# Attention with relative bias on one core: adds shared by VectorE and GpSimd, five bias tables a head kept by parity

## The diff under test

Of the twelve steps of a group, VectorE adds steps 6, 8 and 10 into `acc_d` (two additions) and GpSimd the other nine into `acc_p` (eight additions); GpSimd then adds the two into `acc` (`merge`). The additions of VectorE stand behind the second `max_unit` of batch 5, and of batch 0 of the next group. The nine blocks of the bias tables hold only five different ones, by the difference of the column blocks; these are kept, twice, for heads of even and odd number, and ScalarE builds the five for the next head with two columns in each of 40 batches (80 columns a head, before 144). The loop over heads is unrolled by two, so that the parity is a constant. `acc_d` takes the place of `hots_in`. The core of the diff:

```diff
-BIAS_BUILDS = {0: ((7, 0), 4, 1), 1: ((9, 0), 3, 1), 2: ((0, 0), 4, 0)}
-BIAS_USED = {0: 8, 1: 10, 2: 0}
-BIAS_COLS = NCB * CB
+BIAS_ORDER = (2, 1, 0, 3, 4)
+BIAS_AT, BIAS_PER = (1, 0), 2
-ADDS = NP - 1
+DVE_STEPS = (6, 8, 10)
+POOL_STEPS = tuple(s for s in range(NP) if s not in DVE_STEPS)
+DVE_ADDS, POOL_ADDS = len(DVE_STEPS) - 1, len(POOL_STEPS) - 1
-    for cb, (at, per, ahead) in BIAS_BUILDS.items():
-        n = (gg * NK + k - at[0] * NK - at[1]) * per
-        for i in range(max(n, 0), min(n + per, BIAS_COLS) if n >= 0 else 0):
-            yield cb, i // CB, i % CB, ahead
+    n = (gg * NK + k - BIAS_AT[0] * NK - BIAS_AT[1]) * BIAS_PER
+    for i in range(n, n + BIAS_PER):
+        if 0 <= i < ND * CB:
+            yield BIAS_ORDER[i // CB], i % CB
-def adds_through(s):
-    return max(s, 1)
+def adds_through(steps, s):
+    return max(steps.index(s), 1)
+def steps_before(steps, s):
+    return [n for n in steps if n < s]
...
-            hots_in = sb("hots_in", [128, 2, GQ], F32, two)
+            acc_d = sb("acc_d", [128, 2, GQ], F32, two)
-            col_t = sb("col_t", [128, NCB, NCB, CB], F32, two)
+            col_t = sb("col_t", [128, ND, CB], F32, two)
...
-            head(0, True, False)
-            with eng.Fori(1, HEADS - 1) as h:
-                head(h, False, False)
-            head(HEADS - 1, False, True)
+            head(0, 0, True, False)
+            with eng.Fori(0, HEADS // 2 - 1) as i:
+                head(2 * i + 1, 1, False, False)
+                head(2 * i + 2, 0, False, False)
+            head(HEADS - 1, 1, False, True)
...
 # SyncE, inside head
-                    if gg == 4 and not last:
-                        sp.wait_ge(bias_ready, NCB * BIAS_COLS * (h + 1))
+                    if gg == 0 and not last:
+                        sp.wait_ge(bias_ready, ND * CB * (h + 1))
...
 # TensorE, key_sums
-                pe.wait_ge(pool_added, ADDS * (G + 1))
+                pe.wait_ge(acc_merged, G + 1)
...
 # ScalarE, pair_free
-                act.wait_ge(pool_added, ADDS * G + adds_through(old))
+                if old in DVE_STEPS:
+                    act.wait_ge(dve_added, DVE_ADDS * G + adds_through(DVE_STEPS, old))
+                else:
+                    act.wait_ge(pool_added, POOL_ADDS * G + adds_through(POOL_STEPS, old))
...
-            def bias_column(h, cb, kb, j):
+            def bias_column(odd, d, j):
-                    bias[:, cb, kb, :].rearrange("p (u j) -> p u j", j=CB)[:, :, j], row_t[:], ACT.Identity,
-                    bias=col_t[:, cb, kb, j:j + 1]).then_inc(bias_ready, 1)
+                    bias[:, odd, d, :].rearrange("p (u j) -> p u j", j=CB)[:, :, j], row_t[:], ACT.Identity,
+                    bias=col_t[:, d, j:j + 1]).then_inc(bias_ready, 1)
...
-                        for cb, kb, j, ahead in bias_columns(gg, k):
-                            if not (ahead and last):
-                                if kb == 0 and j == 0:
-                                    wait(act, unit_maxed, NU * (HG * h + BIAS_USED[cb]))
-                                    act.wait_ge(bias_in, 32 * (h + ahead + 1))
-                                bias_column(h + ahead, cb, kb, j)
+                        if (gg, k) == BIAS_AT and not last:
+                            wait(act, unit_maxed, NU * HG * h)
+                            act.wait_ge(bias_in, 32 * (h + 2))
+                        for d, j in bias_columns(gg, k):
+                            if not last:
+                                bias_column(1 - odd, d, j)
...
 # GpSimd
             def add_pair(h, gg, s):
                 G = HG * h + gg
+                at = POOL_STEPS.index(s)
+                if at == 1:
+                    wait(pool, acc_merged, G)
                 pool.wait_ge(exp_done, NP * G + s + 1)
-                wait(pool, pool_added, ADDS * G + s - 1)
-                src = acc_p[:] if s > 1 else pT[:, pair_buffer(gg, 0)]
-                if s == NP - 1:
-
-                    wait(pool, sums_ready, G)
-                    dst = acc
+                if at == 1:
+                    src = pT[:, pair_buffer(gg, POOL_STEPS[0])]
                 else:
-                    dst = acc_p
-                nc.gpsimd.tensor_tensor(dst[:], src, pT[:, pair_buffer(gg, s)], ALU.add).then_inc(pool_added, 1)
-
-            for kb in range(NCB):
-                build_bias(0, kb)
+                    pool.wait_ge(pool_added, POOL_ADDS * G + at - 1)
+                    src = acc_p[:]
+                nc.gpsimd.tensor_tensor(acc_p[:], src, pT[:, pair_buffer(gg, s)], ALU.add).then_inc(pool_added, 1)
+
+            def merge(h, gg):
+
+                G = HG * h + gg
+                pool.wait_ge(pool_added, POOL_ADDS * (G + 1))
+                pool.wait_ge(dve_added, DVE_ADDS * (G + 1))
+                wait(pool, sums_ready, G)
+                nc.gpsimd.tensor_tensor(acc[:], acc_d[:], acc_p[:], ALU.add).then_inc(acc_merged, 1)
+
+            for d in BIAS_ORDER[:NCB]:
+                build_bias(d)
             subtract_columns(0)
             for n in range(FIRST_ROWS):
                 sum_rows(n, ROW_ORDER[n])
-            for kb in range(NCB):
-                build_bias(1, kb)
+            for d in BIAS_ORDER[NCB:]:
+                build_bias(d)
             pool.wait_ge(onehots_set, 1)
-            def head(h, first, last):
+            def head(h, odd, first, last):
                 for gg in range(HG):
                     for k in range(NK):
                         for n in range(2 * k - 2, 2 * k):
-                            if n > 0:
+                            if n in POOL_STEPS[1:]:
                                 add_pair(h, gg, n)
-                            elif n < 0 and not (first and gg == 0):
+                            elif n < 0 and not (first and gg == 0) and NP + n in POOL_STEPS:
                                 add_pair(h, gg - 1, NP + n)
+                        if k == 0 and not (first and gg == 0):
+                            merge(h, gg - 1)
                         if (gg, k) in ROW_BUILDS:
                             n, ahead = ROW_BUILDS[gg, k]
                             if not (ahead and last):
                                 if n == 0:
                                     subtract_columns(h + ahead)
-                                pool.wait_ge(pool_added, ADDS * (HG * h + gg) + adds_through(2 * k - 1))
+                                pool.wait_ge(pool_added, POOL_ADDS * (HG * h + gg) + len(steps_before(POOL_STEPS, 2 * k)) - 1)
                                 sum_rows(ND * (h + ahead) + n, ROW_ORDER[n])
             over_heads(pool, head)
             for n in (NP - 2, NP - 1):
-                add_pair(HEADS - 1, HG - 1, n)
+                if n in POOL_STEPS:
+                    add_pair(HEADS - 1, HG - 1, n)
+            merge(HEADS - 1, HG - 1)
             pool.wait_ge(sums_ready, NGROUPS)
             for par in range(2):
...
 # VectorE
-            def max_unit(h, gl, u, banks, early=False):
+            def max_unit(h, odd, gl, u, banks, early=False):
-                    dve.wait_ge(bias_ready, BIAS_COLS * (NCB * (h + gl // HG) + cb + 1))
+                    dve.wait_ge(bias_ready, CB * (ND * (h + gl // HG) + NCB + cb))
-                    in1=bias[:, cb, c, row:row + KU], scale=1.0, scalar=LOWEST,
+                    in1=bias[:, (odd + gl // HG) % 2, cb - c + NCB - 1, row:row + KU], scale=1.0, scalar=LOWEST,
...
+            def add_pair(h, gg, s):
+                G = HG * h + gg
+                at = DVE_STEPS.index(s)
+                dve.wait_ge(exp_done, NP * G + s + 1)
+                if at == 1:
+                    wait(dve, acc_merged, G)
+                    src = pT[:, pair_buffer(gg, DVE_STEPS[0])]
+                else:
+                    dve.wait_ge(dve_added, DVE_ADDS * G + at - 1)
+                    src = acc_d[:]
+                nc.vector.tensor_tensor(acc_d[:], src, pT[:, pair_buffer(gg, s)], ALU.add).then_inc(dve_added, 1)
-                max_unit(0, w // NU, w % NU, ps[:, 2 * (w % 3):2 * (w % 3) + 2, :], early=True)
+                max_unit(0, 0, w // NU, w % NU, ps[:, 2 * (w % 3):2 * (w % 3) + 2, :], early=True)
-            def head(h, first, last):
+            def head(h, odd, first, last):
-                                max_unit(h, gl, u, ps_max)
+                                max_unit(h, odd, gl, u, ps_max)
+                            if i == 1 and 2 * k - 2 in DVE_STEPS[1:]:
+                                add_pair(h, gg, 2 * k - 2)
+                            elif i == 1 and k == 0 and NP - 2 in DVE_STEPS and not (first and gg == 0):
+                                add_pair(h, gg - 1, NP - 2)
...
+            if NP - 2 in DVE_STEPS:
+                add_pair(HEADS - 1, HG - 1, NP - 2)
```

More of the change, by code:

```diff
@@ L136, in attention_kernel @@
         with ExitStack() as two:
-            bias = sb("bias", [128, NCB, NCB, UR * CB], BF16, two)
+            bias = sb("bias", [128, 2, ND, UR * CB], BF16, two)
```

(25 more changed lines are left out.)

## The program it belongs to

```python
def layer(x, w_qkv, w_out, rel_row_tab, rel_col_tab):   # x: (2, 64, 48, 512) f32; 8 heads of 64
    y = group_norm(x, 32)                               # biased variance, eps 1e-5
    q, k, v = split(y.reshape(2, 3072, 512) @ w_qkv)    # (2, 8, 3072, 64) each
    attn = einsum('bhqd,bhkd->bhqk', q, k) * 64 ** -0.5
    attn += rel_row_tab[row_q - row_k + 63] + rel_col_tab[col_q - col_k + 47]   # for each head
    out = einsum('bhqk,bhkd->bhqd', softmax(attn), v)
    return x + out.reshape(2, 3072, 512) @ w_out
```

## The kernel as it stood

| | |
|---|---|
| median of 3 runs | 3537.38 us (3534.56 to 3541.32) |
| the profiled execution | 3538.64 us, its span 3536.6 us |
| TensorE (PE) busy | 3216.9 us, 91% |
| GpSimd (POOL) busy | 2761.7 us, 78% |
| ScalarE (ACT) busy | 1999.8 us, 57% |
| VectorE (DVE) busy | 1937.8 us, 55% |
| PE, ACT, POOL, DVE busy in 1555 to 1888 us | 321.49, 231.58, 321.50, 198.90 of 333 us |

### Its profile

How to read it: one execution, slowest core, us unless ns; L and a number is a source line. 1 busy time by engine, 2 the same in 40 slices (tenths; PEclk the granted TensorE clock), 3 DMA queues, 4 the chain that set the end, 5 groups by cost and what they waited for, 6 DMA issues and landing times. The chain is left out here.

```text
span 3536.6 us, 64831 instructions
## 1 busy us (share of the span) xinstructions
PE 3216.9 (91%) x22280; PEld 2018.2 (57%) x22280; DVE 1937.8 (55%) x3161; ACT 1999.8 (57%) x2619; POOL 2761.7 (78%) x1127
## 2 busy tenths in 40 slices
PE   4999949998999899989999999899989999999566
PEld 3888825555555555555555555555555555555355
DVE  6332266556655665565556555665665566554233
ACT  2222236487648765875587558756874688444110
POOL 0000069999999999999999999999999999999421
PEclk9999969999999999999999999999999999999788
DMA  6655621211121112011202020202020202012798
GB/s 229 177 155 153 172 65 32 56 33 47 33 57 33 48 36 62 24 51 34 61 24 60 25 61 25 59 25 65 24 56 26 67 24 56 24 54 50 199 277 222
DMA packets 276325, 263.62 MB, mean 75 GB/s; under 512 B 173456, under 2 KB 175504, under 8 KB 274960
## 3 DMA queue, kind: packets, MB, share of 16 engines
q1 hardware_dynamic: 275984, 259.25, 26.8%
HBM read 157.91 MB, written 101.06 MB: 73 GB/s over the span
## 5 line engine op out<-in xcount | busy, mean ns | idle before, releaser
L889 POOL TENSOR_TENSOR acc_p<-acc_p,pT 128x1024 f32<-128x1024 f32 x864 | 2094.0, 2424 | 90.5 <-POOL rows_sum L864 6.4
L1043 DVE CUSTOM_DVE_ANT_0 junk<-ps,bias 128x1024 bf16<-128x1024 f32 x1152 | 1410.2, 1224 | 999.0 <-PE ps L595 992.4
L780 ACT ACTIVATE pT<-ps 128x1024 f32<-128x1024 f32 x1152 | 1146.6, 1048 | 716.3 <-PE ps L640 708.9
L659 PE MATMUL ps<-pT,v_sb 128*64 128x512 f32 x4608 | 1122.0, 608 | 0.0
L640 PE MATMUL ps<-q_rows,rows 63*128 63x256 f32 x4608 | 930.7, 283 | 0.0
L631 PE MATMUL ps<-q_hi,k_st 64*128 64x512 f32 x2304 | 925.1, 402 | 0.0
L629 PE MATMUL ps<-q_hi,k_st 64*128 64x512 f32 x2304 | 922.2, 400 | 0.5 <-ACT pT L780 0.2
L633 PE MATMUL ps<-q_rows,k_st 64*128 64x512 f32 x2304 | 911.0, 395 | 0.0
L640 PEld LDWEIGHTS ps<-q_rows,rows 63*128 63x128 f32 x4608 | 879.8, 191 | 13.8
L595 PE MATMUL ps<-k_max,q_hi 64*128 64x512 f32 x2304 | 548.1, 458 | 170.9 <-DVE maxes L1043 144.4
L784 ACT ACTIVATE bias<-row_t,col_t 128x120 bf16<-128x120 f32 x1056 | 643.6, 975 | 0.9
(11 more groups left out here) (69 smaller groups left out, 2301.8 us busy)
## 6 DMA issues: line engine op xcount, KB each, us to landing
q_scratch<-qk_stage SPq DMA_DIRECT2D x96, 256.0 KB, 3.8
k_scratch<-qk_stage SPq DMA_DIRECT2D x96, 256.0 KB, 3.2
q_hi<-q_scratch SPq DMA_DIRECT2D x192, 128.0 KB, 2.8
k_st<-k_scratch SPq DMA_DIRECT2D x48, 512.0 KB, 3.6
o_scratch<-o_stage SPq DMA_DIRECT2D x96, 256.0 KB, 2.1
o_in<-o_scratch SPq DMA_DIRECT2D x96, 256.0 KB, 12.4
x_sb<-in_xT SPq DMA_DIRECT2D x8, 1536.0 KB, 10.1
v_scratch<-v_stage SPq DMA_DIRECT2D x48, 256.0 KB, 2.6
```

Of the source, the lines that this page charges most:

```text
L659: mm = nc.tensor.matmul(ps_o[half * D:(half + 1) * D, :], v_sb[:, j, :], pT[:, pair_buffer(at, s), half, :], start=(s == 0), stop=(s == NP ...
L780: nc.scalar.activation(pT[:, pair_buffer(gg, s)], ps[:, bank:bank + 2, :], ACT.Exp).then_inc(exp_done, 1)
L889: nc.gpsimd.tensor_tensor(dst[:], src, pT[:, pair_buffer(gg, s)], ALU.add).then_inc(pool_added, 1)
L1043: nc.vector.tensor_tensor_reduce(out=junk[:, c, :], in0=banks.rearrange("p a n -> p (a n)"), in1=bias[:, cb, c, row:row + KU], scale=1.0, ...
```

## Expected

The prediction took the TensorE-VectorE maxima loop, 27.1 us, to bound plain groups. Its terms, 47 + 130 - 67 = 110 us slower, were cut to 60 us: 3597 us, between 3490 and 3690 us.

## On the chip

The edit cost 1.5% of the run time.

The changed kernel took 3593.27 us (median of 4 runs, 3586.55 to 3599.86) against 3539.35 us for the kernel before (4 runs of the same comparison): ratio 1.015, 95% interval 1.0134 to 1.0165, so 54 us slower. The span of its profiled execution is 3591.8 us.

A forecast was written before the change was run, and what follows sets the result against it.

The forecast's parts named there:

- The bound: Attention stage, plain groups: TensorE and VectorE's loop over the one maxima bank takes 27.1 us, so relieving GpSimd buys nothing.
- ScalarE's columns: ScalarE sheds 496 bias columns of 0.98 us but mostly waits for TensorE; counted as nothing.
- What a late table costs: Groups building a query-side table: VectorE's 2.83 us wait shortens by some 1.8 us in 37 builds, 67 us won.
- The additions in plain groups: VectorE's two adds take 1.8 and 1.15 us, less 1.07 us gap each: 0.8 us, over 59 groups 47 us.
- The additions in building groups: Both adds fall among the four corrections without a gap and cost their full 3.5 us in 37 builds: 130 us.
- The step that was judged, not worked out: Sum of 110 us slower cut to 60 us, since GpSimd will often be idle and both VectorE operations quicker.
- a doubling that grows with size: VectorE's correction takes 0.65 us alone, 1.30 us beside GpSimd's adds; an add slowed likewise takes about 2.3 us.

## Afterwards

### Why the prediction was right, and where its terms were not

**The main cause.** The change makes the kernel 54 us slower because the two additions that VectorE took over stand in the two batches in which it also puts four corrections into each query-side table. There VectorE has no gap left, TensorE has to wait for the one maxima bank to be emptied, and in a build read from the timeline three of the six operations put in also waited for an operation of GpSimd to end. With the additions left out and all else as changed, the kernel took 3441 us against 3593 us: they cost 152 us. With them kept and the table builds begun in batch 1 in place of 3, it took 3454 us. With additions and corrections kept in place, and seven of GpSimd's eight adds of a group cut to 4 of 512 queries so that it hardly ran beside them, it took 3448 us (one run): the waiting for GpSimd is needed for the loss too. The relief of GpSimd gave back 98 us (3539 - 3441). The difference of the two, 152 - 98 = 54 us, is the measured one by its making and no test of its own.

**A sum over gaps holds it together.** A plain group takes 27.1 us, and "a build" is what a table build adds to this. The two batches in which a table is corrected have four gaps of VectorE of 0.88, 0.69, 0.89 and 1.07 us, 3.5 us. A build costs what is put between the maxima, less that. From 560 to 3210 us, by 36 builds: before, corrections and waits (187.5 + 94.8) / 36 = 7.8, less 3.5 is 4.3 us, measured 4.8 us. Changed: (211.8 + 20.3) / 36 + 2.16 + 1.22 = 9.8, less 3.5 is 6.3 us, measured 6.65 us. Without the additions: 5.9 - 3.5 = 2.4 us, measured 2.45 us. With GpSimd's adds cut: 5.85 - 3.5 = 2.35 us, measured 2.7 us. With the corrections cut to 8 columns (of which the mean still lasted 0.97 us): 8.05 - 3.5 = 4.5 us, measured 5.5 us. What is lacking is about what VectorE waited for TensorE in these four gaps, by the timelines: 0.36 us a build before, 0.48 us in the changed kernel, 0.09 us without the additions, 0.30 us with GpSimd's adds cut, 0.98 us with the corrections cut. TensorE's clock has a part in this: in one build it was granted 0.50 of full speed (1.2 GHz) from 1668 to 1673 us, and VectorE waited 1.22 us for it after its last correction. From 560 to 3210 us the mean granted clock was 0.98 before, 0.97 in the changed kernel and 1.00 without the additions. So at most some 0.4 us of the 4.2 us that the additions cost in a build is TensorE's; no run holds the clock fixed.

**The bound (right for a plain group).** The prediction held that a plain group is set by the loop of TensorE and VectorE at 27.1 us, so that taking adds off GpSimd buys nothing there. All kernels whose additions fell into free gaps show 27.1 us, the one without any addition on VectorE too. But it is TensorE's own work more than the loop: over such a group the profile has TensorE busy for all of the 27.09 us, before and after, and no matmul waits for VectorE.

**ScalarE's columns (right).** 496 bias columns fewer were counted as nothing. Alone, with their loop, the tables gave 3536.56 against 3538.7 us.

**What a late table costs (mis-sized).** It put 67 us on the shorter wait for the table, as 1.8 us in each of 37 builds, a share that it judged and did not work out. The wait itself fell from 99.0 to 22.2 us, 77 us, and the whole relief was worth 98 us. The prediction took eleven adds of GpSimd at 11 x 2.42 = 26.7 us, their mean length. Started one behind the other they take 27.05 us, as the last adds of two plain groups in GpSimd's timeline before show:

```profile
2022.96 2.38 POOL L889 TENSOR_TENSOR acc<-acc_p,pT 128x1024 f32<-128x1024 f32 x1
...
2050.01 2.37 POOL L889 TENSOR_TENSOR acc<-acc_p,pT 128x1024 f32<-128x1024 f32 x1
```

So before the change GpSimd could win back next to nothing in plain groups of 27.1 us, and what it lost to a table's sum (3.25 us) came out as a longer group. From 560 to 3210 us it waited 0.6 us for exponentials in all: GpSimd set the pace of the whole stage. Without VectorE's additions, but with GpSimd's eight adds and merge, it waited 460.8 us for them and a build fell from 4.8 to 2.45 us, 37 x 2.35 = 87 us.

The prediction had no term for the end of the stage: from the last maximum to the output stage it was 57.6 us before, 42.9 us after, and 42.1 us without VectorE's additions. That is GpSimd's lag: in the kernel before, its last add ended 49.2 us after the start of the last maximum, in the changed kernel its last merge 34.9 us after it. Once no maxima are left a group takes 24.1 us in the changed kernel (from merge to merge), and the eleven adds of the kernel before take 27.4 us there.

**The additions in plain groups (wrong).** It took 1.8 and 1.15 us for the two, 0.8 us over the gap, 47 us in 59 groups. They cost nothing: both took 1.22 us. The first did run beside a GpSimd add, but it came first, and GpSimd waited. In the changed kernel's timelines, VectorE's and GpSimd's:

```profile
1633.36 1.22 DVE L1090 TENSOR_TENSOR acc_d<-pT 128x1024 f32<-128x1024 f32 x1
```

```profile
1629.08 2.40 POOL L901 TENSOR_TENSOR acc_p<-acc_p,pT 128x1024 f32<-128x1024 f32 x1 [1.68 <-ACT pT L792]
1633.50 3.34 POOL L901 TENSOR_TENSOR acc_p<-acc_p,pT 128x1024 f32<-128x1024 f32 x1 [2.02 <-ACT pT L792]
```

GpSimd's add, 2.40 us else, is recorded with 3.34 us, and GpSimd has time to spare.

**The additions in building groups (right in kind, too small).** It took their full 3.5 us in 37 builds, 130 us. They last 2.16 + 1.22 = 3.4 us, and cost 37 x (6.65 - 2.45) = 155 us, or 4.2 us a build. On top come, in each build, 0.45 us more of waiting for the table (20.3 against 4.1 us in 36 builds), 0.14 us of longer corrections and 0.39 us more of waiting for TensorE; 4.4 us by this sum.

**The step that was judged, not worked out.** The terms came to 110 us slower and were cut to 60 us, because both operations might be quicker where GpSimd is idle. The result lies at 54 us, but the cut stood for other things: 47 us too much in plain groups, 31 us too little for the relief, 22 us too little in building groups (152 against 130 us). GpSimd was not idle beside the first addition of a building group, which took 2.16 us there. The prediction had the direction and its cause right; that the size came out within 6 us is luck, by errors that cancel.

### What to carry to other kernels

Before work goes to the engine with the lowest busy share, look at where in the period its gaps lie: the same two additions cost 152 us beside other extra work and, with that work begun two batches earlier, the whole change was 2.4% faster than the kernel before. Of two engines that can shut each other out, let the one on the chain come first: the other then pays the wait out of its slack. An engine that never waits, as GpSimd before the change, sets the pace of the stage even where another seems to set each plain group. And where groups differ, price the change for each kind of group; a mean over all of them hid both the free and the costly ones.

### What the runs showed of the hardware

VectorE and GpSimd don't share: an operation of one with two inputs in SBUF waits for the running one of the other to end, and its record holds the wait. A correction on 8 columns took from 0.22 to 2.46 us. The correction on 448 columns took 0.69 us alone and 2.66 us where GpSimd's next add had just begun. The addition took 1.22 us alone, and 2.39 us where it was issued 1.1 us into a GpSimd add. My prediction had read the 1.30 us of a correction beside GpSimd as a doubling that grows with size; it is a wait that doesn't depend on the size. The maxima, which read PSUM and one bias table in SBUF, took 1.22 us beside GpSimd and without it.

The Trainium skill, page "SBUF — State Buffer", section "SBUF: two separate sides", says that the pair of ports which both engines use is "an exclusive lock, not a bandwidth split", taken for a whole instruction by whichever starts first, and that on VectorE it takes two SBUF inputs (against an operation of GpSimd that reads SBUF) or a two-port mode to need it. By that rule the question for each addition is only which engine starts first. The traces here agree in both directions: 2.39 us for 1.22 us on VectorE, 3.34 us for 2.40 us on GpSimd.

A stall of TensorE of 3.62 us was followed by 5 us at a granted clock of 0.50, and eight products took 3.7 us in place of 1.94 us; VectorE then waited 1.22 us for TensorE. So a stall of VectorE's making can cost a second time after it is over.
